# Block sums of two weight tiles moved from VectorE to GpSimd, with the gathers around them in another order

**Profile.** How to read it: one execution, slowest core, us unless ns; L and a number is a source line. 1 busy time by engine, 2 the same in 40 slices (tenths; PEclk the granted TensorE clock), 3 DMA queues, 4 the chain that set the end, 5 groups by cost and what they waited for, 6 DMA issues and landing times.

```text
span 448.3 us, 5486 instructions
## 1 busy us (share of the span) xinstructions
PE 437.9 (98%) x1942; PEld 355.9 (79%) x1942; DVE 337.3 (75%) x414; ACT 222.6 (50%) x293; POOL 203.8 (45%) x173
## 2 busy tenths in 40 slices
PE   8998999999999799999999999999999999999997
PEld 4686788888777688888888878888888888888886
DVE  3758899888887774356777768868788578999922
ACT  4505485566555424335677755655556544474200
POOL 0373798889854500700004779796987400000000
PEclk9999999999999999999999999999999999999999
DMA  8982212211123547475459716847749146886623
GB/s 267 250 291 68 72 47 70 96 48 17 20 29 95 144 171 292 190 259 193 183 181 302 316 47 205 282 146 236 255 154 307 55 164 257 321 295 189 215 109 140
DMA packets 29449, 78.20 MB, mean 174 GB/s; under 512 B 2480, under 2 KB 15936, under 8 KB 27760
## 3 DMA queue, kind: packets, MB, share of 16 engines
q1 hardware_dynamic: 25392, 66.08, 42.5%
q0 software_dynamic: 3456, 11.09, 8.8%
q10 hardware_dynamic: 576, 0.72, 0.5%
HBM read 57.15 MB, written 20.73 MB: 174 GB/s over the span
## 4 chain that ended last, share of the span: by engine, by line
PE 82%; DVE 9%; issue 3%; ACT 2%; DMA 2%; another core or an unknown queue 1%; SPq 0%; DVEq 0%; ACTq 0%
PE ps L1959 10%; PE ps L1961 10%; PE ps L1960 10%; PE ps L1704 6%; PE ps L1705 6%; PE ps L1708 6%; PE ps L2074 5%; PE ps L2073 5%; PE ps L2072 5%; PE ps L1827 4%; PE ps L1829 4%; PE ps L1828 4%; DVE h_lo L1125 2%; DMA res<-in_xT 2%; PE ps L1942 2%
## 5 line engine op out<-in xcount | busy, mean ns | idle before, releaser
L1125 DVE TENSOR_TENSOR ring_lo<-raw,ring_hi 128x1792 fp32r<-128x1792 f32 (+3 forms) x24 | 48.2, 2011 | 11.9 <-ACT ring_hi L761 11.8
L1959 PE MATMUL ps<-zt_hi,ring_hi 128*128 128x512 f32 x140 | 54.7, 391 | 0.0
L1961 PE MATMUL ps<-zt_hi,ring_lo 128*128 128x512 f32 x140 | 54.5, 389 | 0.0
L1960 PE MATMUL ps<-zt_lo,ring_hi 128*128 128x512 f32 x140 | 54.5, 389 | 0.0
L761 ACT ACTIVATE ring_hi<-raw 128x1792 fp32r<-128x1792 f32 (+1 forms) x23 | 37.9, 1648 | 21.1 <-PE ps L1961 10.4
L636 POOL DMA_INDIRECT scale<-in_sc_gu,idx_gu x20 | 28.0, 1398 | 29.4 <-DVE idx_dn L1162 16.7
L1704 PE MATMUL ps<-h_hi,d_hi 128*128 128x512 f32 x88 | 34.2, 389 | 0.0
L1705 PE MATMUL ps<-h_lo,d_hi 128*128 128x512 f32 x88 | 34.2, 389 | 0.0
L1827 PE MATMUL ps<-yt_hi,ring_hi 128*128 128x512 f32 x72 | 28.4, 394 | 3.7 <-DVE snap L1319 3.7
L1959 PEld LDWEIGHTS ps<-zt_hi,ring_hi 128*128 128x128 f32 x140 | 26.3, 188 | 6.1 <-DVE snap L1519 0.4
L1961 PEld LDWEIGHTS ps<-zt_hi,ring_lo 128*128 128x128 f32 x140 | 26.3, 188 | 5.5
(11 more groups left out here) (261 smaller groups left out, 1190.1 us busy)
## 6 DMA issues: line engine op xcount, KB each, us to landing
ad_raw<-in_w1T SPq DMA_DIRECT2D x8, 1024.0 KB, 4.9
wd<-down_weights SPq DMA_DIRECT2D x7, 1024.0 KB, 5.5
down_weights<-dhi SPq DMA_DIRECT2D x7, 896.0 KB, 4.6
down_weights<-dlo SPq DMA_DIRECT2D x7, 896.0 KB, 4.4
raw<-in_gu SPq DMA_DIRECT2D x12, 512.0 KB, 3.6
wd<-down_weights SPq DMA_DIRECT2D x7, 768.0 KB, 5.6
draw<-in_d SPq DMA_DIRECT2D x7, 512.0 KB, 4.5
res<-in_xT SPq DMA_DIRECT2D x1, 2048.0 KB, 7.8
```

What stands on the lines that cost most here:

```text
L1125: dve.tensor_tensor(dst, src, hi_part.bitcast(F32), ALU.subtract).then_inc(done_sem, 1)
L1959: pe.matmul(ps[:, bank, :], ring1_hi[s][:, w], z_hi[:, t], start=first and k == 0, stop=False, skip_group_check=True)
L1960: pe.matmul(ps[:, bank, :], ring1_hi[s][:, w], z_lo[:, t], start=False, stop=False, skip_group_check=True)
L1961: ins = pe.matmul(ps[:, bank, :], ring1_lo[s][:, w], z_hi[:, t], start=False, stop=k == 1, skip_group_check=True)
```

**Old kernel.**

- median of three runs: 448.3 us (447.82 to 450.13)
- profiled execution: 450.13 us, span 448.3 us
- TensorE, VectorE, ScalarE, GpSimd busy: 98%, 75%, 50%, 45%
- granted clock of TensorE: full in all 40 slices (digit 9)
- chain that ended last: TensorE 82%, VectorE 9%
- TensorE's waits, 60 to 240 us: 3.7 us, 4 times, all for VectorE's combine at line 1319
- VectorE, sums of tile 9; of tile 10: 122.64 to 124.30 us; 132.80 to 134.47 us
- VectorE, `nibbles_dn`; `add_zeros_dn`: 112.72 us for 1.42; 142.97 us for 1.62
- VectorE, 141.03 to 149.79 us: no gap: low part of tile 10, zeros, combines, two dequantizations

**Computes.**

```python
y    = L0_cond(x, itok_B_0_7, W, Wr, A, B)       # base product + top-2 LoRA experts
w_gu = sc_gu[g] * (nibbles(qweight_gu) - (nibbles(qzeros_gu)[g] + 1))   # 512 x 2*1376
gate, up = split(y @ w_gu)
h    = silu(gate) * up
w_d  = sc_dn[g] * (nibbles(qweight_down) - (nibbles(qzeros_down)[g] + 1))  # 1376 x 512
x    = x + h @ w_d
...
x    = x + ffn1(einsum("bsi,boi->bso", x, weight[itok_B_3_7]))  # rmsnorm, silu(g)*u, down
```

**Change tried.** The sums of tiles 9 and 10 are formed by GpSimd instead of VectorE, with the same four operations. GpSimd's 11 zero-point gathers are split 4, 4, 3 instead of 3, 4, 4, and the first four now come ahead of the sums of tile 7; the sums of tile 10 come between the scale gathers of parts 0, 1 and those of parts 2, 3. On VectorE the nibble pass over the down weights moves from the frame of tile 6 to that of tile 7.

```diff
--- before.py
+++ after.py
@@ -697,15 +697,17 @@
             sums_gu(5)
             scales_gu(5)
             sums_gu(6)
+            pool.wait_ge(s_zdk, 16)
+            zeros_dn(0, 4)
             sums_gu(7)
-            pool.wait_ge(s_zdk, 16)
-            zeros_dn(0, 3)
+            zeros_dn(4, 8)
             sums_gu(8)
-            zeros_dn(3, 7)
-            zeros_dn(7, FT0)
+            zeros_dn(8, FT0)
+            sums_gu(9)
             pool.wait_ge(s_wlo, FT0 - 1)
             for g in range(2):
                 scales_dn(g)
+            sums_gu(10)
             pool.wait_ge(s_wlo, FT0)
             for g in range(2, 4):
                 scales_dn(g)
@@ -1290,18 +1292,6 @@
             def h_split(i):
                 dve.wait_ge(s_hhi, i + 1)
                 lo(h_lo[:, i, :], h_raw[:, i, :] if i in BLOCK_TILES else sil[i][:, :], h_hi[:, i, :], s_hlo)
-
-            def sums_gu(i):
-                n = sum_at("q", i)
-                a21, a11, a12, a22, s1, s2, s3, s4 = blocks0(i % 2)
-                dve.wait_ge(s_wf, i + 1)
-                dve.tensor_tensor(s1, a21, a22, ALU.add).then_inc(s_sum[1], 1)
-                dve.tensor_tensor(s3, a11, a21, ALU.subtract).then_inc(s_sum[3], 1)
-                dve.wait_ge(s_sum[1], n)
-                dve.tensor_tensor(s2, s1, a11, ALU.subtract).then_inc(s_sum[2], 1)
-                dve.wait_ge(s_sum[3], n)
-                dve.wait_ge(s_sum[2], n)
-                dve.tensor_tensor(s4, a12, s2, ALU.subtract).then_inc(s_sum[4], 1)
 
             def y_c_11(i):
                 dve.wait_ge(s_p[2], frame(i) + 1)
@@ -1382,9 +1372,7 @@
                     w_lo(i + 1)
                 else:
                     w_lo_dn(0)
-                if i in (7, 8):
-                    sums_gu(i + 2)
-                if i == 6:
+                if i == 7:
                     nibbles_dn()
                 if i == 9:
                     add_zeros_dn()
```

**Outcome.** Run time went up by 1.3%.

The changed kernel takes 454.05 us (median of four runs, 453.07 to 454.74) against 448.06 us before: a ratio of 1.013 with a 95% interval of 1.0083 to 1.0177, about 6 us slower. The profiled execution took 455.26 us (span 453.5 us).

A forecast was written before the change was run, and what follows sets the result against it. TensorE was taken to set the pace in layer 0's blocked gate/up tiles; -1.0 (relief) + 1.8 (tile 8) + 2.6 (tile 10) = +3.4 us gave 451.7 us, range 449.0 to 454.5.

The forecast's parts named there:

- TensorE bounds the stage, and GpSimd's lateness reaches it: Blocked gate/up tiles of layer 0: TensorE sets the pace, 9.5 us of matmuls a tile; no later wait takes lateness back.
- The other side: Small ScalarE and VectorE gaps absorb frame 7's and most of frame 9's lateness: 448.0 us; within half a per cent 0.27.
- The relief on VectorE: Two block sums leave VectorE in frames 7 and 8; short waits of frames 6 and 8 vanish: -1.0 us.
- The gathers ahead of the sums: Eight gathers and two sums on GpSimd end near 121 us, tile 8 about 2 us late, mostly passed on: +1.8 us.
- Tile 9's sums fit: GpSimd's sums for tile 9, moved from VectorE, are in time and add nothing.
- Tile 10 is surer: Tile 10's sums behind four scale gathers come 2.6 us late for ScalarE's split, added in full to TensorE's wait: +2.6 us.

**Why the prediction was right in its direction and short in its size.**

The main cause of the 6 us is the order of GpSimd's queue at its front: four zero-point gathers ahead of the sums of tile 7 and four more ahead of those of tile 8, so that the high parts of these tiles wait for GpSimd. With all sums on GpSimd but each ahead of its time the kernel took 447.35 us (ratio to before 0.9997); with only the front gathers as in the change it took 453.46 us (1.0127), the change itself 454.05 us (1.013).

- **TensorE bounds the stage, and GpSimd's lateness reaches it (right).** The forecast was 451.7 us with a range of 449.0 to 454.5 us and 0.68 on slower; the time is 454.05 us. Nothing took the loss back later: TensorE had no wait for a late operand behind the frame of tile 9 (the frame of a tile ends with its product 4). The other side, that small gaps absorb the lateness and the time stays at 448.0 us, did not come. One way was not in the forecast: beside VectorE's combine, ScalarE's queue holds a copy that product 3 needs behind the late split, and TensorE waited 1.13 and 0.55 us for it in the frames of tiles 7 and 9.
- **The relief on VectorE: "Gone can be at most the short waits of frames 6 and 8, about 0.45 and 0.54 us with restart: some 1 us" (failed).** Those waits, worth 0.45 and 0.55 us, did vanish, but with all sums in time the kernel took 0.9997 of the time before (0.9969 to 1.0025, so a gain of up to 1.4 us is not excluded), and its trace shows no net relief: TensorE's loss in frame 7 rose from 0.54 to 1.50 us and in frame 9 from 2.74 to 3.57. GpSimd's sums of tile 9 run beside VectorE's low part of tile 8, which takes 3.22 us instead of 2.02, and in frame 9 VectorE waits 0.71 us for a scale gather. The relief was counted without what the moved work costs its neighbour.
- **The gathers ahead of the sums: "About 2 us late, most of it passed on through VectorE's combine: +1.8" (right mechanism, mis-sized).** This is the term that carried the error. Tile 8 came 2.9 us late in the changed kernel's trace (ScalarE idle 3.70 us, where 0.84 is what an undelayed frame has): eight gathers and two sets of sums took 22.4 us behind the sums of tile 6, and not 21.5. More than all of the lateness was passed on: TensorE lost 4.01 us in that frame where it had lost 0.54. VectorE's chain from its low part to the combine took 6.77 us where it had taken 5.86, since one subtraction of 1.22 us took 2.84. And tile 7, which the forecast did not look at, was 2.8 to 2.9 us late in three of the four profiles with this front: ScalarE idle 3.68 to 3.71 us. Alone, the late front is worth 1.3% by the ratios (1.0127 less 0.9997), about 5.8 us, not 1.8; its interval is wide (1.002 to 1.0234), but the kernel with the late front and tile 10's sums on VectorE says the same (454.48 us, 1.0157). The forecast's own numbers had room for it: from 99.45 us, where the sums of tile 6 end in the kernel before, 6 us of gathers and 3.3 to 5.1 us of sums end at 108.8 to 110.6 us, and TensorE released tile 7 at this time (ScalarE's timeline, kernel before):

```profile
108.89 1.71 ACT L761 ACTIVATE ring_hi<-raw 128x1792 fp32r<-128x1792 f32 x1 [0.84 <-PE ps L1829]
```

- **"Tile 9's sums fit" (right).** In the changed kernel TensorE, not GpSimd, released the high part of tile 9.
- **"Tile 10 is surer", 2.6 us late and added in full (right alone, wrong in the sum).** The 2.6 us rest on a slip: four gathers end at 138.28 us, and 3.3 us of sums behind them end at 141.6, not 141.9, so 2.3 us late. With only tile 10's sums moved the split was 2.1 us late and the kernel took 451.27 us, 3.5 us more; with only that tile late among all-GpSimd orders it took 450.44 us (1.0046). But giving this tile back to VectorE in the changed kernel brought nothing: 454.48 us. Behind a late front its place adds 1.8 us in the profiled stage (from the high part of tile 5 to VectorE's first addition to the residual) and nothing that the medians resolve.
- **The clock was left out of the sum without a reason, and its part is the smaller one.** Behind waits of 2.56 and 3.90 us the granted clock fell to 1.2 GHz: the mean of the stretches was 0.89 and 0.81, and matmuls started 0.43 us apart instead of 0.227, which lost 4.2 us in the profiled execution. With those waits filled by matmuls whose results nobody reads, the clock stayed at 1.0 in every run and the kernel took 453.2 us. So 0.85 us of the median came back, within the spread of the runs; the profiled stage was 2.4 us shorter (106.5 for 108.9). How small the clock's part is stays open; the waits are the larger one. The Trainium skill, TensorE: Matmul & The Clock Gate, "Wait — 56ns, not 53.3ns?", gives 426.7 ns from one matmul of 512 columns to the next at the lower level and 215.7 ns at the full one; the trace agrees on the first, and has 227 ns for the second, which is the number used here.

The sum said -1.0 + 1.8 + 2.6 = 3.4 us. What the runs put in its place is about 0 for the relief, about 6 for the front, and little for tile 10 on top, the fall of the clock included in each. The range held the time because one term was short and another did not add; that the forecast of 451.7 us came within 2.4 us of the time is in part luck.

**What to carry to other kernels.**

Before work moves to an engine with idle time, list for each result the moment its reader would take it and what stands ahead of it in that engine's queue; here the same operations in another order were worth 1.3%. A gather or a wait for something that comes late belongs behind the sums that are already possible (GpSimd stood still for 7.45 us with tile 10's sums behind the wait, 4.9 us of it with the tile ready). And a lateness alone and on top of another are two different prices: undo one part, and run it by itself, before a sum is believed.

**What the runs showed of the hardware.**

In these traces VectorE and GpSimd slow each other where they work in on-chip memory at the same time. VectorE's timeline in the changed kernel has this subtraction (1.22 us in the frames beside it), and GpSimd's has the sums of tile 9 at the same time:

```profile
122.79 2.84 DVE L1127 TENSOR_TENSOR h_lo<-h_raw,h_hi 128x1024 fp32r<-128x1024 f32 x1
```

```profile
122.42 0.75 POOL L672 TENSOR_TENSOR raw<-raw 128x256 f32<-128x256 f32 x1
123.12 0.74 POOL L673 TENSOR_TENSOR raw<-raw 128x256 f32<-128x256 f32 x1
123.82 0.73 POOL L675 TENSOR_TENSOR raw<-raw 128x256 f32<-128x256 f32 x1
```

The subtraction ended at 125.63 us, 1.1 us behind the third of these sums, so it seems to have waited out more than one GpSimd instruction. It goes the other way as well: the sum at line 673 took GpSimd 0.73 us at best and 2.59 us beside VectorE's low part in the kernel before:

```profile
101.31 2.59 POOL L673 TENSOR_TENSOR raw<-raw 128x256 f32<-128x256 f32 x1
```

```profile
101.27 2.03 DVE L1125 TENSOR_TENSOR ring_lo<-raw,ring_hi 128x1792 fp32r<-128x1792 f32 x1
```

The Trainium skill, SBUF — State Buffer, "SBUF: two separate sides", says that the two share a pair of ports that one instruction holds while the other waits, also where VectorE has two inputs from this memory and GpSimd reads it. The rows of both pairs are of that kind, and the trace agrees that one engine stands while the other runs.

The length of a wait did not alone say whether the clock falls. It fell behind a wait of 2.56 us in the changed kernel, and with tile 10 given back to VectorE behind one of 2.59 us. It did not behind one of 2.58 us in the kernel before (at 149.94 us, mean clock 1.00 from 149 to 153 us), nor behind the 3.41 us of this row, from TensorE's timeline with all sums in time:

```profile
146.92 0.47 PE L1815 MATMUL ps<-yt_hi,ring_hi 128*128 128x512 f32 x1 [3.41 <-DVE snap L1309]
```
